# A two-layer graph network: four consecutive edges per partition, summed on VectorE before two scatter products

### What is the reference?

```python
x[6250, 128]; src[200000]; dst[200000]  # dst sorted
edge_attr[200000, 128]

# layer 0
msg = relu(concat([x[dst], x[src], edge_attr, u[0]]) @ W1.T + b1)
agg = segment_sum(msg, dst)
y = relu(concat([x, agg, u[0]]) @ W2.T + b2)
x = layernorm(x + y)

# layer 1
h = relu(concat([x[src], x[dst], edge_attr]) @ msg_w1 + msg_b1)
msg = h @ msg_w2 + msg_b2
agg = segment_sum(msg, dst) / max(count(dst), 1)
y = relu(concat([x, agg]) @ upd_w1 + upd_b1) @ upd_w2 + upd_b2
x = layernorm(x + y)
```

### Which lines change?

The edges of a group are laid out so that partition p holds edges 4p to 4p+3, not one edge of each of four tiles. A partition's four edges have sorted destinations, and the fast path now asks that they take at most two values. VectorE computes from the Relu output in PSUM the sum of all four edges (`TB[0]`) and the sum of those whose destination differs from the last edge's (`TB[1]`, with 0/1 factors `m4`). TensorE does two scatter products: `TB[0]` with the one-hot `S` of the last destination, and `TB[1]` with `SD`, the one-hot of the first destination less `S`. The counts come from `SC` and a matrix of fours. The addition of the source rows and Relu work in the PSUM bank, which is now held until the four VectorE steps of `runs` are done. The one-hot rows `ST` move from VectorE (one comparison) to ScalarE (Abs, then Relu of 1 - x). Scatter and accumulation come one group later. The number and size of the gathers and of the loads stay.

```diff
-R_EA, R_PB, R_BC, R_Q, R_ST, R_S, R_M, R_PT, R_U = 2, 4, 2, 10, 3, 6, 3, 4, 2
-R_C = 3
+R_EA, R_PB, R_BC, R_Q, R_ST, R_S, R_PT, R_U = 2, 4, 2, 10, 3, 6, 4, 2
+R_C, R_T = 3, 3
...
-DUE = [g + 3 for g in READY]
+DUE = [g + 4 for g in READY]
...
+        m4 = dstE[:, :, :].rearrange("p g j -> p (g j)").bitcast(F32).rearrange("p (g j) -> p g j", j=J)
...
                 if i == 2:
                     e.wait_ge(s_bas, 32)
                     link(e.tensor_reduce(wrow[:, :], third[:, :], AX, ALU.add))
-                    e.tensor_scalar(bank[6][:, 0:NGP], basE, wrow[:, 0:1], None, ALU.add)
-                    e.tensor_copy(bank[6][:, NGP:NGP + W], iotaf[:, :])
+                    e.tensor_scalar(nb[:, :], basE, wrow[:, 0:1], -1.0, ALU.add, ALU.mult)
+                    e.tensor_copy(bank[6][:, 0:W], iotaf[:, :])
                 if i == 3:
                     e.wait_ge(s_dst, 16)
                     link(e.tensor_tensor(relE[:, :, :], dstE[:, :, :], basE.unsqueeze(2).broadcast_to([P, NGP, J]), ALU.subtract))
                 if i == 4:
+                    e.tensor_tensor(m4, relE[:, :, :], relE[:, :, J - 1:J].broadcast_to([P, NGP, J]), ALU.not_equal)
                     link(e.memset(stat[:, :], 0.0))
                     e.tensor_reduce(stat[:, 0:1], flat[:, 0:full], AX, ALU.max)
                 if i == 5:
                     e.tensor_reduce(stat[:, 2:3], flat[:, 0:full], AX, ALU.min)
+                    link(e.tensor_tensor(ne, relE[:, :, 1:J - 1], relE[:, :, 0:1].broadcast_to([P, NGP, J - 2]), ALU.not_equal))
                 if i == 6:
-                    e.tensor_copy(stat[0:VP, 1:2], flat[0:VP, full:full + 1])
-                    link(e.tensor_copy(stat[0:VP, 3:4], flat[0:VP, full:full + 1]))
-                    e.memset(relE[VP:P, NG - 1, VJ:VJ + 1], -1.0)
-                    e.memset(relE[:, NG - 1, VJ + 1:J], -1.0)
+                    link(e.tensor_tensor(ne, ne, m4[:, :, 1:J - 1], ALU.mult))
+                    e.tensor_reduce(stat[:, 5:6], ne.rearrange("p g j -> p (g j)"), AX, ALU.max)
+                if i == 7:
+                    e.tensor_reduce(stat[0:VP, 1:2], relE[0:VP, NG - 1, :], AX, ALU.max)
                     e.wait_ge(s_lim, NU)
                     link(e.tensor_tensor(lim[:, :], lim[:, :], baseI[:, 0:NG], ALU.subtract))
+                    e.tensor_reduce(stat[0:VP, 3:4], relE[0:VP, NG - 1, :], AX, ALU.min)
                     link(e.tensor_reduce(stat[0:1, 4:5], lim[:, :], AX, ALU.max))
-                    e.tensor_scalar(vio[:, 4:5], stat[:, 4:5], 0.0, None, ALU.is_gt)
+                    e.tensor_scalar(vio[:, 4:6], stat[:, 4:6], 0.0, None, ALU.is_gt)
                     e.tensor_scalar(vio[:, 0:2], stat[:, 0:2], float(W - 1), None, ALU.is_gt)
                     link(e.tensor_scalar(vio[:, 2:4], stat[:, 2:4], 0.0, None, ALU.is_lt))
                     e.tensor_reduce(vsum[:, :], vio[:, :], AX, ALU.add).then_inc(s_flag, 1)
+                if i == 8:
+                    e.tensor_copy(relF[:, :, :], relE[:, :, 0:J:J - 1])
+                    link(e.tensor_reduce(m4[:, :, J - 1], m4[:, :, 0:J - 1], AX, ALU.add))
+                    link(e.tensor_scalar(m4[:, :, J - 1], m4[:, :, J - 1], 1.0 / J, None, ALU.mult))
...
         f_eaT, at = carve(at, [R_EA, LQ * GE])
-        M, at = carve(at, [R_M, J, D])
-        S, at = carve(at, [R_S, J, W])
-        S16, at = carve(at, [R_S, W], BF16)
+        S, at = carve(at, [R_S, W])
+        SD, at = carve(at, [R_S, W])
+        SC, at = carve(at, [R_S, W], BF16)
+        TB, at = carve(at, [R_T, 2, D])
...
-                        e.wait_ge(f_pb[i % R_PB], 16 * (i // R_PB + 1))
+                        if i >= R_C:
+                            e.wait_ge(v_tb, STEPS * (i - R_C + 1))
                         for j in range(J):
+                            if j == 1:
+                                e.wait_ge(f_pb[i % R_PB], 16 * (i // R_PB + 1))
                             e.matmul(bank[i % R_C][:, j * D:(j + 1) * D], f_eaT[:, k % R_EA, (g % LQ * J + j) * P:(g % LQ * J + j + 1) * P], wc[l], start=(j == 0), stop=False)
                         e.wait_ge(v_st, i + 1)
                         for j in range(J):
-                            if j == J - 1 and i >= 4:
-                                e.wait_ge(v_ag, i - 3)
+                            if j == J - 1 and i >= 5:
+                                e.wait_ge(v_ag, i - 4)
                             last = e.matmul(bank[i % R_C][:, j * D:(j + 1) * D], ST[0:K, i % R_ST, j * P:(j + 1) * P], PB[0:K, i % R_PB, :], start=False, stop=(j == J - 1))
                         last.then_inc(v_C, 1)
-                    if 2 <= g < NG + 2:
-                        i = l * NG + g - 2
+                    if 3 <= g < NG + 3:
+                        i = l * NG + g - 3
                         if g >= NG and i >= 2:
                             e.wait_ge(v_ag, i - 1)
-                        e.wait_ge(v_rl, i + 1)
-                        for j in range(J):
-                            last = e.matmul(bank[4 + i % 2][:, 0:W], M[:, i % R_M, j, :], S[:, i % R_S, j, :], start=(j == 0), stop=(j == J - 1))
+                        e.wait_ge(v_tb, STEPS * (i + 1))
+                        o = bank[4 + i % 2]
+                        e.matmul(o[:, 0:W], TB[:, i % R_T, 0, :], S[:, i % R_S, :], start=True, stop=False)
+                        last = e.matmul(o[:, 0:W], TB[:, i % R_T, 1, :], SD[:, i % R_S, :], start=False, stop=True)
                         if l == 0:
-                            last = e.matmul(bank[4 + i % 2][:, W:2 * W], onesb[:, :], S16[:, i % R_S, :], start=True, stop=True)
+                            last = e.matmul(o[:, W:2 * W], foursb[:, :], SC[:, i % R_S, :], start=True, stop=True)
                         last.then_inc(v_A, 1)
...
         def fast_scalar(e):
+            def rows_hot(i):
+                l, g = divmod(i, NG)
+                k = l * NQ + g // LQ
+                if g % LQ == 0:
+                    e.wait_ge(f_bc[k % R_BC], 16 * (k // R_BC + 1))
+                st = ST[0:K, i % R_ST, :]
+                e.activation(st, bc[0:K, k % R_BC, (g % LQ) * GE:(g % LQ + 1) * GE], ACT.Abs, bias=nb[0:K, g:g + 1]).then_inc(v_ab, 1)
+                e.wait_ge(v_ab, i + 1)
+                e.activation(st, st, ACT.Relu, bias=1.0, scale=-1.0).then_inc(v_st, 1)
+
             def root(l, u):
                 n = UN[u][1]
                 e.wait_ge(u_var, l * NU + u + 1)
...
                             hidden_relu(u)
                     if g < NG:
                         i = l * NG + g
+                        if i == 0:
+                            rows_hot(0)
+                            rows_hot(1)
+                        if i + 2 < 2 * NG:
+                            rows_hot(i + 2)
                         e.wait_ge(v_tt, i + 1)
-                        m = M[:, i % R_M, :, :].rearrange("p j d -> p (j d)")
+                        m = bank[i % R_C][:, :]
                         e.activation(m, m, ACT.Relu).then_inc(v_rl, 1)
...
-            def rows_hot(e, i):
-                l, g = divmod(i, NG)
-                k = l * NQ + g // LQ
-                if g % LQ == 0:
-                    e.wait_ge(f_bc[k % R_BC], 16 * (k // R_BC + 1))
-                e.tensor_tensor(ST[0:K, i % R_ST, :], bank[6][0:K, g:g + 1].broadcast_to([K, GE]),
-                                bc[0:K, k % R_BC, (g % LQ) * GE:(g % LQ + 1) * GE], ALU.is_equal).then_inc(v_st, 1)
+            def runs(e, i, l, g):
+                m = bank[i % R_C][:, :].rearrange("p (j d) -> p j d", d=D)
+                t, b, k = TB[:, i % R_T, 0, :], TB[:, i % R_T, 1, :], STEPS * i
+                e.wait_ge(v_rl, i + 1)
+                e.tensor_scalar(b, m[:, 2, :], m4[:, g, 2:3], None, ALU.mult).then_inc(v_tb, 1)
+                e.tensor_reduce(t, m.rearrange("p j d -> p d j"), AX, ALU.add).then_inc(v_tb, 1)
+                e.wait_ge(v_tb, k + 1)
+                e.scalar_tensor_tensor(out=b, in0=m[:, 1, :], scalar=m4[:, g, 1:2], in1=b, op0=ALU.mult, op1=ALU.add).then_inc(v_tb, 1)
+                e.wait_ge(v_tb, k + 3)
+                e.scalar_tensor_tensor(out=b, in0=m[:, 0, :], scalar=m4[:, g, 0:1], in1=b, op0=ALU.mult, op1=ALU.add).then_inc(v_tb, 1)
 
             def mean(u):
                 w, b = UN[u][1] * P, UN[u][0] * P
...
                 for g in range(LAST + 10):
                     i = l * NG + g
                     if g < NG:
-                        if i == 0:
-                            rows_hot(e, 0)
-                        if i + 1 < 2 * NG:
-                            rows_hot(e, i + 1)
-                        if g > 3:
-                            e.wait_ge(v_ag, i - 3)
-                        rel = relE[:, g, :].unsqueeze(2).broadcast_to([P, J, W])
-                        io = bank[6][:, NGP:NGP + W].unsqueeze(1).broadcast_to([P, J, W])
-                        e.tensor_tensor(S[:, i % R_S, :, :], io, rel, ALU.is_equal).then_inc(v_s, 1)
```

(85 more changed lines are left out.)

### What did one profiled run look like?

One profiled execution on the slowest core, in us unless ns is written; L12 is line 12 of the kernel. 1 busy time (PEld: TensorE's weight loads), 2 busy tenths in 40 slices (PEclk: granted clock), 3 DMA queues, 4 the chain that ended last, 5 costly groups with the idle time before them and its releaser, 6 DMA issues.

```text
span 4824.8 us, 47116 instructions
## 1 busy us (share of the span) xinstructions
PE 3390.5 (70%) x16880; PEld 3155.0 (65%) x16880; DVE 1612.0 (33%) x3988; ACT 590.9 (12%) x1005; POOL 2966.8 (61%) x3156
## 2 busy tenths in 40 slices
PE   4777776776777777777746666677676667776777
PEld 3666666766666667666746666666666666666666
DVE  3333333333333333333323333333333233323223
ACT  1111111111111111111111101111111111111111
POOL 5666666666566666665646666666666666666664
PEclk6555555555555555555565555555555555555556
DMA  6333333433343333333323333333333334343332
GB/s 216 114 115 115 114 115 103 130 115 120 100 131 119 104 118 119 119 118 117 120 83 120 120 117 115 115 117 116 115 118 116 115 118 128 115 119 116 117 118 88
DMA packets 290894, 567.95 MB, mean 118 GB/s; under 512 B 166678, under 2 KB 186625, under 8 KB 265692
## 3 DMA queue, kind: packets, MB, share of 16 engines
q1 hardware_dynamic: 173928, 344.29, 21.8%
q0 software_dynamic: 100032, 205.00, 15.8%
q10 hardware_dynamic: 16692, 15.57, 1.0%
HBM read 545.14 MB, written 19.45 MB: 117 GB/s over the span
## 4 chain that ended last, share of the span: by engine, by line
PE 63%; issue 26%; another core or an unknown queue 7%; DVE 2%; DMA 1%; SPq 0%; ACT 0%; DVEq 0%
PE bank L909 27%; PE bank L922 25%; PE bank L914 7%; DMA BIG<-in_dstR 1%; PE bank L847 1%; PE bank L867 0%; PE bank L871 0%; DVE BIG L1131 0%; PE bank L850 0%; PE bank L882 0%; PE bank L884 0%; PE bank L924 0%; PE bank L896 0%; DMA srcE<-in_srcL 0%
## 5 line engine op out<-in xcount | busy, mean ns | idle before, releaser
L251 POOL DMA_INDIRECT Qr<-tabQ,srcE x3126 | 2953.3, 945 | 1814.2 <-issue 890.2
L922 PE MATMUL bank<-BIG 128*128 128x42 f32 x6256 | 1437.2, 387 | 673.4 <-issue 671.1
L922 PEld LDWEIGHTS bank<-BIG 128*128 128x128 f32 x6256 | 1406.9, 314 | 712.1 <-issue 709.3
L909 PE MATMUL bank<-wall,BIG 128*128 128x128 f32 x6256 | 1605.3, 422 | 333.5 <-issue 306.8
L909 PEld LDWEIGHTS bank<-wall,BIG 128*128 128x128 f32 x6256 | 1387.6, 316 | 373.2 <-issue 372.1
L1131 DVE TENSOR_TENSOR BIG<-bank,Qr 128x512 f32<-128x512 f32 x782 | 536.2, 686 | 1551.8 <-remote 1284.9
L1036 ACT ACTIVATE BIG<-BIG 128x512 f32<-128x512 f32 x782 | 492.5, 630 | 3845.2 <-DVE BIG L1131 3236.0
L914 PE MATMUL bank<-BIG 126*128 126x128 bf16 x3128 | 523.8, 300 | 333.5 <-issue 320.1
L914 PEld LDWEIGHTS bank<-BIG 126*128 126x128 bf16 x3128 | 380.0, 141 | 429.5 <-issue 360.8
L1149 DVE TENSOR_TENSOR AC<-AC,bank 128x84 f32 (+1 forms) x782 | 167.8, 215 | 1412.5 <-remote 941.8
L1051 DVE TENSOR_TENSOR BIG<-bank,BIG 126x512 bf16<-126x512 f32 x782 | 533.8, 683 | 127.0 <-DMA BIG<-in_dstR 92.3
(11 more groups left out here) (112 smaller groups left out, 544.0 us busy)
## 6 DMA issues: line engine op xcount, KB each, us to landing
BIG<-in_eaT SPq DMA_DIRECT2D x194, 1024.0 KB
BIG<-in_dstR SPq DMA_DIRECT2D x194, 504.0 KB
Qr<-tabQ,srcE POOLq DMA_INDIRECT x3126
BIG<-tabP SPq DMA_DIRECT2D x782, 31.5 KB
tabP<-BIG SPq DMA_DIRECT2D x12, 384.0 KB
tabQ<-BIG ACTq DMA_DIRECT2D x17, 256.0 KB, 6.3
tabP<-BIG ACTq DMA_DIRECT2D x11, 384.0 KB
X<-in_xN SPq DMA_DIRECT2D x1, 3136.0 KB
```

The source lines that it names most:

```text
L251: e.indirect_dma_start(Q[0:p, i % R_Q, j, :], None, tabQ[l][:, :], bass.IndirectOffsetOnAxis(ap=srcE[0:p, g, j:j + 1], axis=0)).then_inc(f ...
L909: e.matmul(bank[i % R_C][:, j * D:(j + 1) * D], f_eaT[:, k % R_EA, (g % LQ * J + j) * P:(g % LQ * J + j + 1) * P], wc[l], start=(j == 0), ...
L922: last = e.matmul(bank[4 + i % 2][:, 0:W], M[:, i % R_M, j, :], S[:, i % R_S, j, :], start=(j == 0), stop=(j == J - 1))
```

### What were the times without the change?

| what | value |
|---|---|
| time, median of 3 runs | 4829.88 us (4826.46 to 4838.37) |
| the profiled execution: its time, its span | 4826.63 us, 4824.8 us |
| granted TensorE clock, mean | 0.537 of full speed |
| PE busy | 3390.5 us (70%) |
| PEld busy | 3155.0 us (65%) |
| GpSimd (POOL) busy | 2966.8 us (61%) |
| VectorE (DVE) busy | 1612.0 us (33%) |
| ScalarE (ACT) busy | 590.9 us (12%) |
| DMA | mean 118 GB/s |
| one of VectorE's one-hot rows (L1051), one-hot of four tiles (L1122), its sum (L1128), accumulation (L1149) | 683, 322, 429, 215 ns |

### What was predicted before the run?

The prediction took TensorE as the bound before and GpSimd's gathers after: 3890 us of gathers plus 120 us for start, layer change and end, 4010 us, plus some 60 us of stalls gave 4070 us, range 4005 to 4240 us.

### Faster or slower?

Run time stayed within half a per cent, up by 0.37%.

The kernel after takes 4844.22 us (median of 13 runs, 4836.14 to 4857.57), the kernel before 4826.46 us beside it (13 runs). The ratio is 1.0037, 95% interval 1.0026 to 1.0048: slightly slower, where 4070 us were forecast. The profiled execution's span is 4846.6 us.

A forecast was written before the change was run, and what follows sets the result against it.

The forecast's parts named there:

- TensorE sets the pace: Loop over each layer's 391 groups: TensorE bounds the kernel before; chain that ended last 63% PE, 26% "issue".
- The saving of 719 us of work and up to 337 us of gaps: TensorE's scatter products, two of four removed: group falls from about 6.0 to 5.1 us, with gaps 4.7 us.
- The floor of GpSimd, 4010 us: GpSimd's gathers: 3126 at 1.245 us are 3890 us, plus 120 us for start, change of layer and end; least possible.
- VectorE at 3 us per group, 4 us with the wait for Relu: VectorE's work per group after the change, estimated at 3 us, 4 us with the wait; under 5 us, so not limiting.
- The forecast of the slower side: VectorE's dependent steps hold a PSUM bank: 6.3 us per group, about 5050 us; slower by over 0.3% given chance 0.04.

### Why was the prediction wrong?

**The main cause.** The loop goes at about 1.5 us per gather instruction that GpSimd issues, whatever TensorE has to do; four per group make 6.0 us. While gathers stream, there are stretches of some 10 us in which TensorE gets through only one instruction per 0.70 or 1.4 us, and in which the signals of products that it has finished reach the other engines up to 15 us late. The change keeps all four gathers, so the time that it saves on TensorE turns into waiting: TensorE is busy 686 us less and waits 668 us more for VectorE, and VectorE stands idle 1968 us before its accumulations, 1967 of them after the scatter product in question had ended. Three experiments show that the gathers set the pace. With one gather per group instead of four the kernel before took 2333 us instead of 4816 us, and the slow stretches and late signals were gone. With three, before and after took 3723 and 3736 us. With half of the scatter products simply left out of the kernel before, TensorE's busy time fell by 873 us and the time by 65 us (1.3%).

**"TensorE sets the pace": the step that failed.** The prediction read it from the chain, 63% TensorE and 26% "issue", and from the idle time before the scatter products. The "issue" share was the warning: it is time in which TensorE waited for nothing that the profile shows, and the trace had it in gaps of 0.5 to 1.4 us between single instructions that otherwise follow each other in 0.1 to 0.3 us. TensorE's own pace is faster than the 6.0 us per group that was taken for its work. With one gather per group the kernel before needs (2333 - 120) / 782 = 2.8 us on average; at a granted clock of 0.53, about that of the full kernel (0.537), it needs 3.9 us, and at 0.95 it needs 2.4 us.

**The saving of 719 us of work and up to 337 us of gaps.** The work did go: TensorE's busy time fell from 3391 to 2704 us. The gaps didn't go with it: TensorE's idle time with "issue" was 1340 us before and 1351 us after. It mostly moved, from before the scatter products (671 us, now 39) to before the edge products (307 us, now 808). Gaps of "issue" belong to what causes them, not to the instruction behind them, and can't be halved with it.

**The floor of GpSimd, 4010 us.** The 1.245 us from one gather to the next were right (945 ns busy and 0.30 us in the trace after as well). Wrong was to take GpSimd's 868 us of waiting for the addition as slack that a faster TensorE gives back. Those waits are one part of a cycle, as the trace shows it in order of time: gathers stream, TensorE's instructions and signals fall behind, the addition comes late, GpSimd must stop for 4.3 us. In the kernel after, VectorE is released 3.2 us (median) after the last gather has ended, so the stop seems to be what ends the stretch; no run shows that directly. In the kernel after GpSimd's waits are still 858 us. With gathers of 32 rows instead of 128 each took 870 ns instead of 944, the stops grew to 5.3 us, and the kernel took 4888 us. With 0.65 us of other work on GpSimd after every group the waits shrank to 377 us and the kernel took 4799 us. Nor do the bytes of the 1.5 MB loads that come once in four groups cause it: cut to a sixteenth, the kernel took 4854 us.

**VectorE at 3 us per group, 4 us with the wait for Relu.** Its size was about right: busy 2329 / 782 = 2.98 us. In the full kernel that is hidden. It is a second limit for the change: with one gather per group the kernel after takes 2770 us against 2333 us before, with VectorE busy 84% and 57% of the chain. There the change makes a group of 2.8 us, bound by TensorE, into one of 3.4 us ((2770 - 120) / 782), mostly on VectorE. The forecast of the slower side, 6.3 us per group by VectorE's steps, didn't happen; that the time came out on that side at all has nothing to do with its reason.

**The 0.37% slower.** Its cause is open. In one trace each, GpSimd's time grew by 15 us of "issue" and 8 us of waiting for the table `tabQ`, while its waits for the addition fell by 10 us; the spans differ by 22 us. No run takes this small part further.

**What stays open.** Which resource the gather instructions and TensorE share, so that its instructions and signals fall behind and VectorE's and ScalarE's signals don't, isn't shown. It isn't the rows or bytes moved, nor the bytes of the loads. Gather instructions and their DMA packets (32 per gather, with 128 rows as with 32) weren't separated. The Trainium skill's page "DMA: Bandwidth & Descriptors", section "SWDGE vs HWDGE vs iDMA", says that for a DMA issued from GpSimd software on its cores computes the descriptors and appends them to rings in SBUF. A cost that hardly follows the rows (944 ns for 128 rows, 870 ns for 32) would fit software with a large fixed part; that this holds TensorE back the section doesn't say, and no run here shows through what. That the pace is 1.5 us per gather is read off kernels that all have a busy TensorE, with three and four gathers per group; two gathers, and gathers without TensorE, weren't tried.

### What carries over to other kernels?

When an engine shows much "issue" idle time in single gaps of a fixed size, as TensorE did here with 0.70 and 1.4 us, find what else runs in those stretches before you price a saving on it. When another engine waits for "remote" on a single core, look up the instruction that should have signalled it, and whether it had long ended. A wait that comes at a regular beat (here 200 stops of 4.3 us) may be part of a cycle and not slack; the test is cheap, take away work on one side and see whether the beat changes. Here one gather less per group was worth about 1100 us and two scatter products less 65 us, so fewer gather instructions were the thing to look for.

### What did the runs show of the hardware?

- Beside a stream of indirect DMAs from GpSimd, TensorE falls to one instruction per 0.70 or 1.4 us in stretches of about 10 us, in the same way for weight loads and products. In the kernel after a stretch went on so from a granted clock of 1.0 (3506 to 3508 us, two products and two weight loads in 2 us) to one of 0.5. TensorE runs freely again some 3 us after GpSimd's last gather.
- In the same stretches TensorE's signals come late and those of VectorE and ScalarE don't. VectorE is released 3.2 us (median) after GpSimd's last gather has ended, with gathers of 32 rows 4.3 us, with three gathers per group 2.4 us.
- An indirect DMA of 32 rows of 512 bytes keeps GpSimd 870 ns, one of 128 rows 944 ns; both are 32 packets.
- The mean granted clock was 0.537 in the kernel before, where TensorE is busy 70% of the span, and 0.783 in the same kernel with one gather per group, where it is busy 96%. The Trainium skill's page "TensorE: Matmul & The Clock Gate", section "What's actually happening", says that the default is the lower level and that activity releases it. The two means go that way, but the busy share alone doesn't tell the clock here: from 1400 to 1750 us of the kernel with one gather TensorE was busy 99% at a granted clock of 0.53.
